# Output bias of a feed-forward part added in PSUM by two products with a negated identity, and the residual in one VectorE operation

**Trace summary.** The page is one execution under the profiler, slowest core; times in us unless marked ns, Lnnn a source line. Parts: engine busy times, 40 slices in busy tenths (PEclk is TensorE's granted clock), DMA queues, the critical chain, the costliest instruction groups (busy, mean ns, idle before and its releaser), DMA issues.

```text
span 693.7 us, 15454 instructions
## 1 busy us (share of the span) xinstructions
PE 578.6 (83%) x5537; PEld 517.2 (75%) x5537; DVE 515.5 (74%) x1076; ACT 354.8 (51%) x905; POOL 308.7 (45%) x308
## 2 busy tenths in 40 slices
PE   5469999898898999999857999997618999999940
PEld 4268999777787888888747999985615999999940
DVE  6759898679979999998844888985596555555537
ACT  3636676555746554444424767662222555555520
POOL 2848777846731000000012778884304455555420
PEclk9669999999999999999976999999657999999995
DMA  8060000000000000000005000000931122222229
GB/s 238 11 193 2 2 3 2 2 1 1 1 1 1 0 1 1 1 1 1 2 0 181 3 2 3 2 2 6 338 145 53 59 81 78 75 80 77 62 85 317
DMA packets 27731, 36.69 MB, mean 53 GB/s; under 512 B 4156, under 2 KB 22397, under 8 KB 27530
## 3 DMA queue, kind: packets, MB, share of 16 engines
q1 hardware_dynamic: 23914, 25.48, 11.6%
q0 software_dynamic: 3744, 10.23, 4.7%
HBM read 26.39 MB, written 9.31 MB: 51 GB/s over the span
## 4 chain that ended last, share of the span: by engine, by line
PE 48%; DVE 32%; POOL 5%; issue 5%; ACT 4%; DMA 3%; SPq 1%; POOLq 1%; DVEq 0%; ACTq 0%
PE ps L1505 12%; PE ps L1507 10%; PE ps L1506 10%; PE ps L1620 5%; PE ps L1605 4%; PE ps L1936 2%; DVE fhs L729 2%; DVE fh L785 2%; DVE x_sb L986 2%; DVE fha L745 2%; DVE fh L746 1%; DVE fha L744 1%; PE ps L1627 1%; DVE x_sb L721 1%; PE ps L1913 1%
## 5 line engine op out<-in xcount | busy, mean ns | idle before, releaser
L1058 POOL TENSOR_TENSOR p_lo<-prob,p_hi 128x616 f16<-128x616 f32 x64 | 87.2, 1363 | 4.0
L1021 POOL TENSOR_TENSOR rstd<-mv,eps_col 128x4 f32<-128x4 f32 (+3 forms) x11 | 2.4, 217 | 172.9 <-DVE mv L528 172.9
L1052 POOL CAST p_hi<-prob 128x616 f16<-128x616 f32 x64 | 44.6, 697 | 42.8 <-ACT prob L1238 42.7
L1147 POOL DMA_INDIRECT y_rows<-rn,dst_row x39 | 38.7, 992 | 56.1 <-DVE rn L967 56.1
L517 DVE CAST ehT_hi<-ehid 128x512 fp32r<-128x512 f32 x39 | 16.6, 427 | 62.0 <-ACT ehid L1482 62.0
L1238 ACT ACTIVATE prob<-prob 128x616 f32<-128x616 f32 x64 | 46.0, 718 | 28.0 <-DVE prob L641 28.0
L1246 ACT ACTIVATE pT<-ps 128x512 f32<-128x512 f32 (+1 forms) x96 | 46.6, 520 | 22.1 <-PE ps L1605 21.9
L641 DVE TENSOR_TENSOR prob<-ps,smax 128x308 f32<-128x308 f32 x128 | 55.3, 474 | 2.2
L1143 POOL DMA_INDIRECT rn<-x_rows,src_row x39 | 39.8, 1019 | 36.9 <-DVE dst_row L932 25.3
L1468 ACT ACTIVATE eh<-ps 128x512 f32<-128x512 f32 x39 | 23.3, 597 | 56.1 <-PE ps L1507 56.0
L636 DVE TENSOR_REDUCE smax<-ps 128x8 f32<-128x616 f32 x64 | 50.5, 789 | 0.4 <-PE ps L1507 0.4
(11 more groups left out here) (299 smaller groups left out, 2026.0 us busy)
## 6 DMA issues: line engine op xcount, KB each, us to landing
el_w<-in_L_ffn_W_dram SPq DMA_DIRECT2D x16, 512.0 KB, 7.7
eh_w<-y_rows SPq DMA_DIRECT2D x16, 256.0 KB, 5.9
x_sb<-in_x_dram SPq DMA_DIRECT2D x4, 512.0 KB, 7.7
x_rows<-rn SPq DMA_DIRECT2D x4, 512.0 KB, 9.2
out_dram<-x_sb SPq DMA_DIRECT2D x16, 128.0 KB, 3.7
stage<-in_L_xattn_W_dram SPq DMA_DIRECT2D x2, 512.0 KB, 4.0
eb<-in_L_ffn_b_dram SPq DMA_DIRECT2D x1, 1024.0 KB, 9.4
w<-in_L_ffn_w_down_dram SPq DMA_DIRECT2D x1, 704.0 KB, 10.6
```

Source lines behind the costliest of these rows:

```text
L1052: pool.tensor_copy(p_hi[:, t % 2, c], prob[:, t % 2, c]).then_inc(s["hi"], 1)
L1058: pool.tensor_tensor(p_lo[:, t % 2, c], prob[:, t % 2, c], p_hi[:, t % 2, c], ALU.subtract).then_inc(s["lo"], 1)
```

**Old kernel.**

- median of 3 runs: 695.54 us (692.52 to 696.81)
- the profiled execution: 695.59 us, span 693.7 us
- PE, PEld busy: 578.6 us (83%), 517.2 us (75%)
- DVE busy: 515.5 us (74%)
- ACT busy: 354.8 us (51%)
- POOL busy: 308.7 us (45%)

**Task.**

```python
def _L0_xattn_ref(x, y, Wq, bq, Wk, bk, Wv, bv, W1, b1, W2, b2):
    ...
    out = jnp.einsum('bhnm,bmhd->bnhd', attn, v).reshape(B, N, IMAGE_DIM)
    h = jax.nn.relu(out @ W1 + b1)
    return h @ W2 + b2

x = x + jnp.tanh(g_xattn[0]) * _L0_xattn_ref(_layernorm(x, axis=-1), ctx_768, ...)
x = x + jnp.tanh(g_ffn[0]) * _L0_ffn_ref(_layernorm(x, axis=-1), L0_ffn_w_gate, L0_ffn_w_up, L0_ffn_w_down)
x = x + jnp.tanh(g_xattn[1]) * _L1_xattn_ref(...)
x = x + jnp.tanh(g_ffn[1]) * _L1_ffn_ref(...)
```

**Patch.** Before, VectorE scaled b2 by the tanh gate once, and for each tile formed gate x PSUM + b2 in a buffer `upd` and then added `upd` to x_sb. Now VectorE forms once the negated b2, unscaled, in a high and a low part; `down` opens each tile's sum in PSUM with two products of the negated identity and these parts, ahead of the twelve products with W2; and VectorE adds gate x PSUM to x_sb in one operation. For the first tile of each chunk the two products stand ahead of the wait for the low parts of the hidden values.

```diff
--- before.py
+++ after.py
@@ -254,7 +254,8 @@
         hid = mlp.put("hid", [P, 2, FH, 2 * P], F32)
         hT_hi = mlp.put("hT_hi", [P, 2, FH, 2 * P], F32R)
         hT_lo = mlp.put("hT_lo", [P, 2, FH, 2 * P], F32R)
-        upd = mlp.put("upd", [P, 2, D], F32)
+        less_b2_hi = mlp.put("less_b2_hi", [P, D], F32R)
+        less_b2_lo = mlp.put("less_b2_lo", [P, D], F32R)
         wgu_lo = mlp.put("wgu_lo", [P, 2, KD, INTER], F32R)
         w4_a = mlp.put("w4_a", [P, W4], F32)
         fxT_hi = mlp.put("fxT_hi", [P, 2, KD, P], F32R)
@@ -425,6 +426,7 @@
                   (row(wo_hi[:, :, :]), row(wo_lo[:, :, :]), 5)]
 
         V_BANK = (2, 3, 6, 7)
+        bias_parts = {}
 
 
         @block.sync
@@ -710,15 +712,16 @@
             dve.wait_ge(ld["w2"], 32)
             flat = lambda ap: ap.rearrange("p k n -> p (k n)")
             dve.wait_ge(tanh_ready, 1)
-            ch.link(dve.tensor_scalar(b2_row[:, :], b2_row[:, :], tanh_g[:, 0:1], None, ALU.mult))
+            ch.link(dve.tensor_scalar(less_b2_hi[:, :], b2_row[:, :], -1.0, None, ALU.mult))
+            bias_parts["done"] = ch.done(dve.scalar_tensor_tensor(out=less_b2_lo[:, :], in0=b2_row[:, :], scalar=-1.0,
+                                                                  in1=two_parts(less_b2_hi[:, :]), op0=ALU.mult, op1=ALU.subtract))
 
             def mlp_residual(c):
                 for k in range(2):
                     wait(dve, ml["down"], 2 * c + k + 1)
-                    ch.link(dve.scalar_tensor_tensor(out=upd[:, k], in0=ps[:, 4 + k, 0:D], scalar=tanh_g[:, 0:1],
-                                                     in1=b2_row[:, :], op0=ALU.mult, op1=ALU.add))
                     t = 2 * c + k
-                    dve.tensor_tensor(x_sb[:, t], x_sb[:, t], upd[:, k], ALU.add).then_inc(ml["res"], 1)
+                    dve.scalar_tensor_tensor(out=x_sb[:, t], in0=ps[:, 4 + k, 0:D], scalar=tanh_g[:, 0:1],
+                                             in1=x_sb[:, t], op0=ALU.mult, op1=ALU.add).then_inc(ml["res"], 1)
                     wait(dve, ml["res"], t + 1)
                     moments(t)
 
@@ -1680,13 +1683,18 @@
                         ins.then_inc(ml["up"], 1)
 
             def down(c, par):
-                wait(pe, ml["split"], 2 * c + 2)
                 for k in range(2):
                     wait(pe, ml["res"], 2 * c + k - 1)
+                    if c == 0 and k == 0:
+                        pe.wait_ge(dve_done, bias_parts["done"])
+                    pe.matmul(ps[:, 4 + k, 0:D], neg_ident[:, :], less_b2_hi[:, :], start=True, stop=False)
+                    pe.matmul(ps[:, 4 + k, 0:D], neg_ident[:, :], less_b2_lo[:, :], start=False, stop=False)
+                    if k == 0:
+                        wait(pe, ml["split"], 2 * c + 2)
                     for f in range(FH):
                         at = slice(k * P, (k + 1) * P)
                         ins = three(ps[:, 4 + k, 0:D], hT_hi[:, par, f, at], hT_lo[:, par, f, at], w2_hi[:, f], w2_lo[:, f],
-                                    f == 0, f == FH - 1)
+                                    False, f == FH - 1)
                     ins.then_inc(ml["down"], 1)
 
             def open_transpose(out, src, first):
```

**Predicted.** The prediction took VectorE to bound the first feed-forward part up to about 190 us, then TensorE. 6 us won back less 3 us of visible products gave minus 3 us, so 692.6 us, range 688.5 to 697.0.

**Outcome.** Faster: a run takes 0.5% less time than it did.

The changed kernel took 691.59 us (median of 22 runs, 689.77 to 694.87) against 695.52 us of the kernel before (22 runs, 691.53 to 697.57). The ratio is 0.995, 95% interval 0.9935 to 0.9965, which is 2.4 to 4.5 us less; the medians differ by 3.9 us. The span of the profiled execution fell from 693.7 to 691.6 us.

A forecast was written before the change was run, and what follows sets the result against it.

The forecast's parts named there:

- two terms of its sum: First feed-forward part, TensorE: 6 us of waits counted back, less 3 us of visible new products.
- VectorE set the pace, with TensorE close behind: First feed-forward part: VectorE sets the pace to about 190 us (busy 39.0 of 40), TensorE (33.9) takes over afterwards.
- The new operation would take 470 to 480 ns: VectorE's one remaining operation per tile, reading PSUM and x_sb, expected at 470 to 480 ns.
- VectorE would gain 11 us: VectorE loses 16 separate additions to x_sb, 10.9 us; gain about 11 us, over half before 190 us.
- 6 us won back on TensorE's side: TensorE gets back 6 us of its 6.9 us of waits for VectorE; some turns into ScalarE and GpSimd waits.
- The waits of 6.9 us for VectorE: TensorE's waits for VectorE: 3.5 and 1.4 us for x_sb, 2.0 us for the quantized weight at L827.
- the missing part come back as waits for ScalarE: Some of TensorE's 6.9 us turns into waits on ScalarE and GpSimd, whose chains do not shorten; 6 us counted back.
- 3 us of visible products: TensorE's 32 added products of 128x256 cost about 4.3 us, of which 3 us show.
- 1 to 1.5 us of them hide in the wait for the GpSimd split: Even tile's pair stands ahead of TensorE's 2.6 us wait for GpSimd; about 1 to 1.5 of 4.3 us can hide.
- the prediction's 135 ns: Time per TensorE product, from 408 products in 54.9 us of busy time; about 4.3 us for the 32 added.
- minus 3 us: Predicted net change of the kernel: 6 us back on TensorE less 3 us of visible new products.

**Why the prediction was right.**

The change replaced, for each of 16 tiles, two VectorE operations by one and paid with two more TensorE products. The main cause of the gain of 3.9 us is the relief of VectorE, which led the chain of waits in this stage. With that relief alone, the products left out, the kernel took 691.2 us against about 695.3 us before (ratio 0.9944, 0.9918 to 0.997). With the products alone, VectorE's two operations put back, it took 695.3 us, no different from before (ratio 1.0, 0.9983 to 1.0017). The prediction of 692.6 us had this mechanism and its sign; two terms of its sum were too large.

- **VectorE set the pace, with TensorE close behind: right.** Before, the chain from 150 to 190 us was almost all VectorE, the addition to x_sb at 19.7% and the update at 9.0%. After, TensorE's products hold most of it, and VectorE waits 2.5 us for TensorE at the residual.
- **The new operation would take 470 to 480 ns: right,** 473 ns, and never stretched. The old addition took 679 ns in the mean because both its operands were in SBUF while GpSimd worked on SBUF. With the update written back to PSUM and nothing else changed, it took 420 ns. That alone brought little: 694.2 us against 695.3 (ratio 0.9992, 0.9972 to 1.0013), and VectorE's busy time fell by 2.1 us where the additions had lost 4.2. The larger part of the gain comes with the second operation being gone.
- **VectorE would gain 11 us: right for these operations, less in sum.** 7.5 and 10.9 us became 7.6, yet VectorE's busy time in the stage fell only from 64.3 to 56.7 us. Part of the stretch moved elsewhere: the scaling of the weight took 2.72 us in place of 1.76, and the small scale operations of the weights and the activations took 2.5 and 1.3 us in place of 1.2 and 0.4. In return one step of the rounding fell from 4.6 to 3.5 us.
- **6 us won back on TensorE's side: too much.** The waits of 6.9 us for VectorE did vanish, and yet relief without the products was worth about 4 us (2.1 to 5.7). TensorE's idle time in the stage fell from 8.4 us to 4.8 without the products, by 3.6 and not by 6.9. Of the 6.9 us, 3.4 were waits of the weight loads, which overlap with products that still run; this is the likely reason, and no run separates it. The prediction had the missing part come back as waits for ScalarE, but TensorE's longest wait for ScalarE hardly moved, from 2.1 to 2.3 us. Without the products VectorE still led up to 177 us, then ScalarE and TensorE in turn.
- **3 us of visible products: too much by about as much.** The runs with and without them differ by 0.4 to 0.8 us in the medians, and by 2.3 us at most (an estimate from the spread of the runs). The prediction had 1 to 1.5 us of them hide in the wait for the GpSimd split. The traces do not bear that out: this wait was 2.6 us before, 0.6 without the products, and 0.4 and 1.6 in two traces with them. That there was room and not a low price is shown by adding more: the pair issued twice per tile took 695.8 us, four times 703.5 us, 3.8 us and more for each further 32 products. That is 119 ns each; the prediction's 135 ns was near it. The room is likely time in which VectorE still led, as the run with the products alone shows for the old VectorE work; which waits took them in is not shown.

The two mis-sized terms stand on opposite sides of the sum, so it is partly luck that minus 3 us came out near the measured minus 3.9. What stays open is the exact price of the first 32 products: with only nine runs without them the uncertainty is above a microsecond, and the stage times of the traces (67.9 us without at a granted clock of 0.97, 70.9 and 69.1 us with at 0.95 and 1.00) allow 1.2 to 3 us.

**What to carry to other kernels.**

Where two engines are nearly full, work moved from the leading engine to the second pays only until the second leads: here the first 32 products cost about 1 us, and the next 32 gave back the whole gain. So measure the second engine's room with a dose (issue the added work twice with halved operands) before you move more to it. Where VectorE operations with both operands in SBUF run beside GpSimd, let one operand come from PSUM. Expect part of the stretch to come back on other operations that read SBUF, even on small ones with one input, and count a gain only if the operation is on the chain. Before you read a saving off two traces, compare the granted clock piece by piece, ahead of the stage too.

**What the runs showed of the hardware.**

The addition with two SBUF operands took 0.42 us alone and up to 2.07 us beside GpSimd, ending about 0.3 us after GpSimd's operation; with one operand in PSUM it took 0.42 us each time, and the update and the new operation kept 0.47 us. A TENSOR_SCALAR of 128x96 with its one input in SBUF took 0.21 us, and 2.26 beside GpSimd. Relief at one place moved the collisions to others, 1.76 to 2.72 us for one operation.

The same kernel's stage took 70.92 us in one trace and 69.11 in another. In the first the granted clock was 0.67 from 140 to 144 us and 0.64 from 188 to 192 us, in the second 1.00 in both; so parts of these stretches ran at the lower level of 1.2 GHz. Ahead of the second drop, from 150 to 190 us, TensorE had been busy for 37.0 of 40 us; in the second trace it was busy for 35.9 of them and the clock stayed at 1.00. What decides between the two is not shown. The first fence below is the first trace, the second fence the second.

```profile
140.00:144.00 4.00, 3.09 (x21) 1.30 (x17) 2.34 (x6) 0.38 (x1) 0.62 (x1) 0.67 0.02 4
...
188.00:192.00 4.00, 3.56 (x20) 3.52 (x21) 2.42 (x5) 1.21 (x5) 3.24 (x5) 0.64 0.00 0
```

```profile
140.00:144.00 4.00, 3.08 (x57) 2.13 (x54) 1.51 (x5) 0.38 (x1) 1.51 (x1) 1.00 0.00 0
...
188.00:192.00 4.00, 2.96 (x25) 2.91 (x26) 3.02 (x8) 1.82 (x6) 3.73 (x4) 1.00 0.00 0
```
